# Backward loop of a delta-rule attention layer: matmuls in 64x64 tiles, one state addition moved from VectorE to TensorE, the halves half a step apart, and nineteen instead of twenty expert tiles at the end

## What was changed

In the backward loop each 128x128 matmul with a block, minus-block or identity matrix becomes two of 64 rows by 64 columns: on the diagonal of the array for `sums`, and on the other two quarters for `add_sum`, whose result so lies with its halves of partitions swapped and is stored in two parts that swap them back. `add_sum` of the step before stands between the two matmuls of `sums`. For half 1 the decayed state is added onto the y product by TensorE (`add_decayed`, with the accumulation into the bank that VectorE wrote), except where the state goes to SBUF, at steps L1 and NT; VectorE's addition stays for half 0. Half 0 runs half a step behind half 1 on all engines, and `add_decayed` is put among the front work by a table of costs. At the end the last pair of expert tiles has one tile, nineteen instead of twenty in all.

```diff
...
             if t is MIXED:
                 return ap.rearrange("p (r d) -> p r d", d=D)
             return ap.rearrange("p (r q d) -> p r q d", q=2, d=D)
+
+        def used(run, k):
+
+            return run.t.last if run.t is MIXED and k == run.n - 1 else U
 
         def over_pairs(run, pair):
...
                                  scr["m"][r].rearrange("(l j) x -> l (j x)", j=HD)).then_inc(s_min, 16)
                 sp.wait_ge(s_bc, r + 1)
                 sums = ucopy.rearrange("p a (b x) -> p (a b) x", b=B // 2)
-                sp.dma_start(scr["b"][r].rearrange("(b p) x -> p b x", p=P),
-                             sums if r else b_out.rearrange("p (b x) -> p b x", b=B)).then_inc(s_bout, 16)
-                sp.wait_ge(s_bout, 16 * (r + 1))
+                kept = sums if r else b_out.rearrange("p (b x) -> p b x", b=B)
+                for at in (0, SUB):
+                    sp.dma_start(scr["b"][r].rearrange("(b p) x -> p b x", p=P)[at:at + SUB],
+                                 kept[P - SUB - at:P - at]).then_inc(s_bout, 16)
+                sp.wait_ge(s_bout, 32 * (r + 1))
                 for vh in (0, 1):
...
                 S.activation(ch_t[q % 2], ch_m[r][:, :, at:at + PIECE, :].rearrange("p j c i -> p c i j"), ACT.Copy
                              ).then_inc(s_cp, 1)
 
+            def copy_u(h, i):
+
+                act.wait_ge(s_uterm[h], i + 1)
+                act.wait_ge(s_bp[h], i + 1)
+                S.activation(ucopy[:, h], bank[2 * h + 1], ACT.Copy).then_inc(s_uc[h], 1)
+
             for i in range(NT):
                 for kind, n in uses(i):
                     if kind == "rk":
                         spread_rk(n)
-                for h in (1, 0):
-
-                    act.wait_ge(s_uterm[h], i + 1)
-                    act.wait_ge(s_bp[h], i + 1)
-                    S.activation(ucopy[:, h], bank[2 * h + 1], ACT.Copy).then_inc(s_uc[h], 1)
                 if i == L1:
+                    begin_again(1)
+                if i:
+                    copy_u(0, i - 1)
+                if i == L1:
+                    begin_again(0)
+                if i == L1 + 1:
                     copy_sums(b_out.rearrange("p (a b) -> p a b", a=2))
+                copy_u(1, i)
                 if i == PIECE_AT:
                     piece(0)
-                if i == L1 - 1:
-                    begin_again(1)
                 front(i)
+            copy_u(0, NT - 1)
             S.activation(warm[:, 2:3], eps[:], ACT.Silu)
             copy_sums(ucopy)
             for h in (0, 1):
...
@@ -1319,18 +1336,20 @@
 
             for i in range(1, NT + 1):
                 coming = 2 if i + 2 == NEED[2] else None
+                if i > 1:
+                    add_u_term(0, i - 2)
                 if i == NEED[2]:
                     p_of(2)
                 add_u_term(1, i - 1)
                 if coming is not None:
                     gate_keys(coming)
-                add_u_term(0, i - 1)
                 if i == NEED[1]:
                     p_of(1)
                 if coming is not None:
                     y_of(coming)
-                for h in (1, 0):
-                    v_times_u(h, i - 1)
+                if i > 1:
+                    v_times_u(0, i - 2)
+                v_times_u(1, i - 1)
                 if coming is not None:
                     y_keys(coming)
                 for n in range(EARLY, NG):
@@ -1349,6 +1368,8 @@
                     G.memset(early[:, late0:late0 + OTHERS.n * D], 0.0).then_inc(s_rowz, 1)
                 if i in (23, 27, NT - 1):
                     route_part((23, 27, NT - 1).index(i))
+            add_u_term(0, NT - 1)
+            v_times_u(0, NT - 1)
             first = NT + 2
 
             SCATTER_AT = [j + 2 if j < 4 else SHARED_EVERY * (j // 4) + j % 4 + 1 for j in range(OTHERS.n)]
...
@@ -1431,7 +1453,7 @@
                     tokens(k + 2)
                 pool.wait_ge(s_to, k + 1)
                 pool.wait_ge(s_eo, k + run.g0 + 2)
-                for u in range(U):
+                for u in range(used(run, k)):
                     G.indirect_dma_start(out_rows, bass.IndirectOffsetOnAxis(ap=e_to[:, k, u:u + 1].bitcast(U32), axis=0),
                                          e_y[:, k % 2, u], None, bounds_check=B * N - 1, oob_is_err=False
                                          ).then_inc(s_sent[k % 2], 16)
...
@@ -1759,7 +1781,7 @@
                     dve.wait_ge(s_mout, 16)
                 if i in (L1, NT):
                     next_state(h, i - 1, state[:, h])
-                else:
+                elif h == 0:
                     next_state(h, i - 1, bank[2 * h])
 
             def step(h, i):
@@ -1772,19 +1794,22 @@
             centre_router()
             keys(1)
             c_keys(0)
+            u_term(1, 0)
+            y_term(1, 0)
             step(0, 0)
+            c_keys(1)
             for i in range(1, NT + 1):
-                u_term(1, i - 1)
-                y_term(1, i - 1)
+                move_on(1, i)
+                if i not in (L1, NT):
+                    step(1, i)
                 u_term(0, i - 1)
-                if i == 1:
-                    c_keys(1)
-                move_on(1, i)
                 y_term(0, i - 1)
                 if i == L1:
+                    step(1, i)
                     move_on(0, i)
                 if i < NT:
-                    step(1, i)
+                    u_term(1, i)
+                    y_term(1, i)
                 if i != L1:
                     move_on(0, i)
                 if i < NT:
...
@@ -2109,9 +2135,13 @@
                 pe.wait_ge(s_rv, 3)
                 filled("te", n, T.matmul(port("te", n)[0:1, 0:P], fb[OTHERS.name]["r_tf"], c["ident"], start=True, stop=True))
 
-            def front(i):
-
-                for kind, n in uses(i):
+            COST = dict.fromkeys(("K", "V", "Q", "F", "G", "c", "gate"), 0.86)
+            COST.update(xT=0.6, xaT=0.6, rowsT=0.6, xmT=0.6, squares=1.04, rk=1.05, ffn_w=0.6, logits=0.5, xmL=0.5,
+                        totals=0.6, ranks=0.6, te=0.2, woT=0.15, woR=0.1, woC=0.3)
+
+            def front(items):
+
+                for kind, n in items:
                     if kind == "te":
                         tile_experts(n)
...
@@ -2251,14 +2281,24 @@
             for h in (0, 1):
                 pe.sem_inc(s_ba[h], 1)
 
+            QUADS = [slice(0, SUB), slice(SUB, P)]
+
             def sums(h, i):
 
                 if i == 0:
                     pe.wait_ge(s_taken[2 * h + 1], PORT_FIRST[2 * h + 1])
                 pe.wait_ge(s_prod[h], i + 1)
                 pe.wait_ge(s_uc[h], i + 1)
-                T.matmul(bank[2 * h + 1], c["block"], work[:, h, 1], start=True, stop=True).then_inc(s_usum[h], 1)
-                T.matmul(bank[2 * h], c["minus"], work[:, h, 0], start=True, stop=True).then_inc(s_red[h], 1)
+                for r in QUADS:
+                    ins = T.matmul(bank[2 * h + 1][r], c["block"][r, r], work[r, h, 1], start=True, stop=True,
+                                   tile_position=(r.start, r.start))
+                ins.then_inc(s_usum[h], 1)
+                if i:
+                    add_sum(h, i - 1)
+                for r in QUADS:
+                    ins = T.matmul(bank[2 * h][r], c["minus"][r, r], work[r, h, 0], start=True, stop=True,
+                                   tile_position=(r.start, r.start))
+                ins.then_inc(s_red[h], 1)
 
             def add_sum(h, i):
 
@@ -2267,18 +2307,35 @@
                 if i == L1:
                     pe.wait_ge(s_bc, 1)
                 pe.wait_ge(s_bp[h], i + 2)
-                T.matmul(bank[4 + h], c["ident"], vterm[:, h], start=i in (0, L1), stop=i + 1 in (L1, NT)
-                         ).then_inc(s_ba[h], 1)
+                for r in QUADS:
+                    to = P - SUB - r.start
+                    ins = T.matmul(bank[4 + h][to:to + SUB], c["ident"][r, r], vterm[r, h], start=i in (0, L1),
+                                   stop=i + 1 in (L1, NT), tile_position=(r.start, to))
+                ins.then_inc(s_ba[h], 1)
+
+            def add_decayed(i):
+
+                pe.wait_ge(s_term[1], i)
+                pe.wait_ge(s_add[1], i)
+                for r in QUADS:
+                    ins = T.matmul(bank[2][r], c["ident"][r, r], decayed[r, 1], start=False, stop=True,
+                                   tile_position=(r.start, r.start), skip_group_check=True)
+                ins.then_inc(s_state[1], 1)
 
             for i in range(NT):
-                for h in (1, 0):
-                    sums(h, i)
                 if i:
-                    for h in (1, 0):
-                        add_sum(h, i - 1)
-                else:
+                    sums(0, i - 1)
+                sums(1, i)
+                if not i:
                     head_sum(1)
-                front(i)
+                work_now = uses(i)
```

(44 more changed lines are left out.)

## The computation

```python
x = x + attention(layernorm(x)); x = x + ffn(layernorm(x))
# attention, for each head:
def step(S, inp):
    qt, kt, vt, at, gft = inp
    bs1 = einsum('bhk,bhkv->bhv', kt, S)
    S1 = S + at[..., :, None] * bs1[..., None, :]
    S2 = exp(gft)[..., None] * S1
    bs2 = einsum('bhk,bhkv->bhv', kt, S2)
    S3 = S2 + at[..., :, None] * bs2[..., None, :] + kt[..., :, None] * vt[..., None, :]
    return S3, einsum('bhk,bhkv->bhv', qt, S3)
# ffn: top-1 of 16 experts with sigmoid score, plus a shared expert
out = shared + expert_out.sum(axis=0)
```

## The kernel as it stood

| what | before |
|---|---|
| median of 3 runs (lowest to highest) | 567.94 us (565.95 to 568.71) |
| profiled execution: time, span | 567.33 us, 565.5 us |
| granted TensorE clock, mean | 0.985 of full speed |
| busy over the span: PE, DVE, POOL, ACT | 508.9 (90%), 472.9 (84%), 386.2 (68%), 271.3 us (48%) |
| chain that ended last: PE, DVE, POOL | 51%, 24%, 8% of the span |
| `u_term` (L1742), 64 of them | 43.5 us, 680 ns each |
| `y_term` (L1748), 64 of them | 44.2 us, 691 ns each |
| GpSimd's u addition (L1318), 64 of them | 80.6 us, 1267 ns each |

### Profiler output for the unedited kernel

How to read it: one execution, slowest core, us unless ns; L and a number is a source line. 1 busy time by engine, 2 the same in 40 slices (tenths; PEclk the granted TensorE clock), 3 DMA queues, 4 the chain that set the end, 5 groups by cost and what they waited for, 6 DMA issues and landing times.

```text
span 565.5 us, 7353 instructions
## 1 busy us (share of the span) xinstructions
PE 508.9 (90%) x2003; PEld 267.5 (47%) x2003; DVE 472.9 (84%) x813; ACT 271.3 (48%) x567; POOL 386.2 (68%) x392
## 2 busy tenths in 40 slices
PE   8799989999999999988888889889999999978992
PEld 6534434455445544334345546554554436543441
DVE  4989999999989999999978899749999998844651
ACT  4556654554455553523244446653544542832431
POOL 3278797978787887876678733445767777766644
PEclk9899999999999999999899999999999999999997
DMA  6920114940000169300061112430000000124540
GB/s 167 208 69 19 39 46 118 298 102 0 2 0 2 38 158 349 87 0 2 0 195 57 38 48 65 112 79 26 28 30 28 20 0 14 53 85 131 132 125 7
DMA packets 40635, 42.07 MB, mean 74 GB/s; under 512 B 4536, under 2 KB 33846, under 8 KB 40216
## 3 DMA queue, kind: packets, MB, share of 16 engines
q1 hardware_dynamic: 36628, 35.08, 23.0%
q0 software_dynamic: 2928, 6.09, 3.7%
q10 hardware_dynamic: 1040, 0.43, 0.3%
HBM read 24.00 MB, written 18.19 MB: 75 GB/s over the span
## 4 chain that ended last, share of the span: by engine, by line
PE 51%; DVE 24%; POOL 8%; issue 8%; ACT 4%; DMA 2%; ACTq 1%; POOLq 0%; SPq 0%; DVEq 0%
DVE grown L1720 6%; PE ps L2260 6%; PE ps L2312 5%; PE ps L2261 5%; PE ps L2270 5%; POOL grown L1318 4%; PE ps L2315 3%; DVE ps L1754 3%; PE ps L2337 3%; PE ps L2326 2%; PE ps L2002 2%; PE ps L2242 2%; PE ps L2388 2%; PE ps L2226 2%; PE ps L2391 2%
## 5 line engine op out<-in xcount | busy, mean ns | idle before, releaser
L1720 DVE TENSOR_TENSOR grown<-ps,steps 128x1536 f32<-128x1536 f32 x64 | 112.2, 1753 | 1.7 <-ACT ps L884 0.2
L1318 POOL TENSOR_TENSOR grown<-grown 128x512 f32<-128x512 f32 x64 | 80.6, 1267 | 42.7 <-DVE grown L1742 42.1
L2260 PE MATMUL ps<-grown,cst 128*128 128x512 f32 x128 | 70.2, 631 | 11.9 <-DVE grown L1720 11.5
L1063 ACT ACTIVATE uv<-ps 128x512 f32<-128x512 f32 x64 | 38.1, 597 | 67.9 <-DVE grown L1742 67.5
L1197 POOL TENSOR_TENSOR uv<-uv,steps 128x512 f32<-128x512 f32 x64 | 67.4, 1075 | 0.0
L2261 PE MATMUL ps<-grown,cst 128*128 128x512 f32 x128 | 66.8, 604 | 0.0
L2270 PE MATMUL ps<-uv,cst 128*128 128x512 f32 x128 | 60.4, 594 | 0.3 <-POOL uv L1197 0.3
L1406 POOL TENSOR_TENSOR early<-state,qT 128x512 f32<-128x512 f32 x22 | 37.9, 1725 | 31.0 <-DVE state L1734 31.0
L1742 DVE TENSOR_TENSOR grown<-ps,steps 128x512 f32<-128x512 f32 x64 | 43.5, 680 | 6.0 <-PE ps L2260 5.5
L1748 DVE TENSOR_TENSOR ps<-ps,steps 128x512 f32<-128x512 f32 x64 | 44.2, 691 | 2.8 <-PE ps L2261 2.7
L1754 DVE TENSOR_TENSOR ps<-ps,grown 128x512 f32<-128x512 f32 x60 | 41.6, 693 | 4.2 <-POOL grown L1318 3.1
(11 more groups left out here) (270 smaller groups left out, 1116.8 us busy)
## 6 DMA issues: line engine op xcount, KB each, us to landing
steps<-gate_up_proj SPq DMA_DIRECT2D x1, 4096.0 KB, 16.8
slot_rows<-no_row SPq DMA_DIRECT2D x1, 2698.5 KB, 14.2
steps<-slot_rows SPq DMA_DIRECT2D x10, 257.0 KB, 2.7
xs_others<-zeros SPq DMA_DIRECT2D x1, 2496.0 KB, 10.9
steps<-xs_others SPq DMA_DIRECT2D x19, 128.0 KB, 2.1
ys_others<-e_y SPq DMA_DIRECT2D x19, 128.0 KB, 1.8
early<-chain_m SPq DMA_DIRECT2D x4, 512.0 KB, 5.6
xf<-x SPq DMA_DIRECT2D x4, 495.0 KB
```

Of the source, the lines that this page charges most:

```text
L1063: S.activation(ucopy[:, h], bank[2 * h + 1], ACT.Copy).then_inc(s_uc[h], 1)
L1318: G.tensor_tensor(decayed[:, h], decayed[:, h], work[:, h, 1], ALU.add).then_inc(s_add[h], 1)
L1720: V.tensor_tensor(grown[:, :, h].rearrange("p e (x w) -> p e x w", w=HD), st, per_col(tile, FF, 3, h, HD), ALU.mult).then_inc(s_prod[h], 1)
L2260: T.matmul(bank[2 * h + 1], c["block"], work[:, h, 1], start=True, stop=True).then_inc(s_usum[h], 1)
```

## Expected

The prediction took VectorE to stay the backward loop's bound, with TensorE holding some steps. Gains of 17.5 us in the loop and 1.5 us at the end, less 1 us, made 18 us: 550 us, between 542 and 562.

## On the chip

Run time went up by 8.1%.

| what | before | after |
|---|---|---|
| median | 566.95 us (564.28 to 568.71, 4 runs) | 612.34 us (612.09 to 612.58, 4 runs) |
| ratio of the times | 1 | 1.0805, 95% interval 1.0758 to 1.0852 |
| span of the profiled execution | 565.5 us | 610.4 us |
| granted TensorE clock, mean | 0.985 | 0.941 |
| DVE busy | 472.9 us (84%) | 458.8 us (75%) |

The kernel became 8% slower. All of it lies in the backward loop: +45.5 us there, +1.8 us in the chain over the chunks, and -2.3 us in what follows, which holds the nineteen tiles; together +45.0 us, beside 44.9 us between the spans.

A forecast was written before the change was run, and what follows sets the result against it.

The forecast's parts named there:

- the term of 1 us for the offset: Backward loop: the half-step offset's run-in and run-out, the new start at L1 and the split store give back about 1 us.
- VectorE stays the bound, at 7.2 us a step; 17.5 us gained: Backward loop: VectorE still bounds, TensorE holding some steps; of 20.8 us of additions taken from VectorE, 17.5 us are gained.
- VectorE's 20.8 us: Backward loop: half 1's 30 of the 60 additions, at 693 ns each, taken from VectorE.
- add_sum runs beside the sums: Backward loop: 64 add_sum matmuls in idle array quarters run beside the sums, giving back up to 55 us of array time.
- My strongest way to slower: Backward loop: tiles differing in rows don't run together, some 6 us more a step, about 740 us; slower at all 0.08.
- 1.5 us for the missing tile: Kernel's end: one scatter fewer, 0.98 us plus 0.30 us of issue, with a little work before it, gains 1.5 us.

## Afterwards

### Why the prediction was wrong

I had forecast 550 us (542 to 562); the kernel took 612.34 us, where it took 566.95 us before. The forecast was VectorE as the bound of the loop, 17.5 us gained by taking 30 additions from it, 1.5 us at the kernel's end, and 1 us lost by the half-step offset with its run-in, the new start and the split store.

**Main cause: a reciprocal that the half-step offset made late.** Each time the norms of four chunks' keys are spread over the heads, VectorE takes the reciprocals behind half 0's grow. The offset moved that grow behind TensorE's sums of half 1, while TensorE's front work, with the matmuls that need the reciprocal, follows those sums directly and stands ahead of half 1's addition. TensorE works in order, so in a typical case it stood 4.58 us and VectorE then 4.81 us for the addition; in six such stalls TensorE waited 27.9 us, and in two smaller ones near the start, for the bank of a reciprocal and for key products, 6.8 us. With only VectorE's key work moved ahead of half 1's u product, the kernel took 565.47 us, 46.9 us less, and VectorE's wait for the addition fell from 29.7 to 1.3 us. The stall at step L1, where no addition stands behind it, cost 6.6 us, as the others did (5.5 to 6.7 us): the stall costs this much without the addition, too. The step that failed is the term of 1 us for the offset: I summed up engines' times, put the waits of the new order at nothing, and never followed an item of the front work through VectorE, ScalarE and TensorE.

**Clock.** I counted every matmul at full clock. Behind four of the six stalls the granted clock was 0.51 to 0.53 for 6.5 us, behind the first and the last it was as low for 3.7 and 4.7 us. With the stalls left in and TensorE given matmuls of zeros meanwhile, the kernel took 598.29 us in its one run, 14.0 us less: 11.6 us of it in the loop, although one stall grew by 3.7 us, since there the matmuls of zeros waited for the reciprocal too. So by estimate some 15 us of the loss are the clock, which also slowed the matmuls that VectorE waited for, and about 33 us the waits at full clock.

**"VectorE stays the bound, at 7.2 us a step; 17.5 us gained": wrong in size even without the stall.** With the reciprocals early, the loop ended 3.0 us earlier than before (GpSimd's first copy of the chain at 281.7 instead of 284.7 us), and four steps took 29.6 to 31.1 us, 7.4 to 7.8 us each, where they had taken 30.3 to 32.3 us. Against the same kernel with half 1's addition on VectorE (575.39 us), TensorE's addition was worth 9.9 us, not 17.5. VectorE's 20.8 us did go, but it then waited 17.1 us for TensorE's block sums, where it waited 9.2 us with its own addition. That kernel with VectorE's addition stands 7.5 us above the one before (ratio 1.0144), so offset, tiles and order together cost more there than they gave. The clock may have a part in both differences: it was 0.94 over the loop in that kernel and 0.99 in the other two. The new start at step L1 has a part too: with the reciprocals early on TensorE's addition, the four steps around it took 0.6 us more than before, the other groups 0.7 to 1.3 us less. How the rest splits between the clock, the run-in and the switches of tile shape stays open; no run separates them.

**"add_sum runs beside the sums": right.** In the changed kernel the first passes of the block matmul (L2293) and of add_sum (L2312) start within 0.02 us of each other:

```profile
119.46 0.65 PE L2293 MATMUL ps<-grown,cst 64*64 64x512 f32 x2
119.48 0.65 PE L2312 MATMUL ps<-uv,cst 64*64 64x512 f32 x2
```

With the reciprocals early and full 128x128 matmuls instead, the kernel took 595.68 us; the tiles were worth 30.2 us there, and 36.6 us with the stalls in (648.9 us, one run). I had put up to 55 us of array time on them. My strongest way to slower, tiles that differ in rows not running together, didn't happen: the four passes of a pair of tiles (L2299 at 137.16 us) took 1.02 us, as two full passes took in the kernel before. The Trainium skill, "TensorEngine Tiling (Array Packing)", Key Properties, says that tiles operate independently and that changing the tiling mode drains the engine. The trace agrees with both: it shows the starts 0.02 us apart, and a later start where the tile shape changes, 1.00 to 1.06 instead of 0.86 us.

```profile
137.16 1.02 PE L2299 MATMUL ps<-grown,cst 64*64 64x512 f32 x4
```

**Switches of tile shape: not in my sum.** With the reciprocals early, the next start where the shape changed came 1.00 to 1.06 us later instead of 0.86 us, three times around the addition in one step. With the addition as one 128x128 matmul between the 128x128 projections the kernel took 561.89 us (ratio 0.9917 to before), 3.6 us less than with it in two tiles; that it is also one matmul fewer wasn't separated.

**The end of the kernel: fits, but isn't shown.** I had forecast 1.5 us for the missing tile; from the last copy of the chain to the last scatter the kernel took 189.8 instead of 192.05 us, 2.3 us less. But in the profiles of all seven kernels with nineteen tiles this stretch took 189.1 to 191.7 us, so 1.5 us are no more than its spread, and the kernel before has one profile. The chain over the chunks ahead of it took 1.8 us more here, and 81.2 to 84.8 us over the profiles.

### What to carry to other kernels

When one half of a loop is shifted against the other, list every side item that an in-order engine handles, and find its producer's place in the new order: an item whose producer moved behind the shifted half now stalls all that stands behind it. Here small operations in the wrong place cost 46.9 us, more than the 18 us that I had forecast as the gain. Try a matmul that stands between two others in their tile shape (3.6 us here). An engine's saved time counts only up to where the next engine becomes the bound. And matmuls that are to keep TensorE busy during a wait must not wait for the same event themselves.

### What the runs showed of the hardware

- A 128x128 float32 matmul of 512 columns in two passes, or a pair of 64x64 tiles, moved the next start by 0.86 us at the full clock; where the shape changed around the tiled addition it was 1.00 to 1.06 us, and with a full-size addition in its place 0.86 to 0.95 us.
- Two 64x64 tiles that differ in rows wrote different partitions of one PSUM bank at the same time, and two more on the other quarters wrote another bank: in the changed kernel, the eight tile passes of a block matmul and an add_sum started at 126.94 us and the next matmul at 127.85 us, 0.91 us for what takes four full-size passes of 0.43 us, 1.72 us, in the kernel before.
- TensorE can add onto values that VectorE wrote into PSUM; such an addition in tiles took 1.08 us at the full clock (L2321 at 132.47 us in the changed kernel), 1.97 us at the lower one (at 151.85 us), and its result was VectorE's input 0.12 us behind its end (153.94 us).
- Each of the six idle stretches of 4.4 to 5.2 us on TensorE ended at the lower clock, and the matmuls behind it ran at 0.51 to 0.54 of full speed for 3.7 to 6.5 us. With matmuls of zeros in the wait the granted clock stayed at 1.00 (110 to 117 us in that run).
